# Products that nothing reads in the rank and message stages, and key spreads moved into one bank ahead of the sums

**Profile.** The page is one execution under the profiler, slowest core; times in us unless marked ns, Lnnn a source line. Parts: engine busy times, 40 slices in busy tenths (PEclk is TensorE's granted clock), DMA queues, the critical chain, the costliest instruction groups (busy, mean ns, idle before and its releaser), DMA issues. The chain is left out here.

```text
span 5637.5 us, 98689 instructions
## 1 busy us (share of the span) xinstructions
PE 4373.6 (78%) x23300; PEld 3467.8 (62%) x23300; DVE 3795.6 (67%) x12481; ACT 2765.4 (49%) x6177; POOL 3492.9 (62%) x3119
## 2 busy tenths in 40 slices
PE   7999777777757674999999978888888888888300
PEld 5777333333334443999999967777777777777300
DVE  5666777777756666989898946566556566656464
ACT  1221333333323332666666656666666666666375
POOL 1111777777777774555555557777777777777332
PEclk9999888888878886999999989999999999999655
DMA  5666100000057665999999955555555555555397
GB/s 159 201 201 192 16 9 9 9 9 9 8 127 193 189 186 156 367 354 370 359 368 362 350 137 122 119 121 121 120 120 122 121 122 121 121 121 120 85 394 281
DMA packets 721257, 940.50 MB, mean 167 GB/s; under 512 B 179231, under 2 KB 632856, under 8 KB 708704
## 3 DMA queue, kind: packets, MB, share of 16 engines
q0 software_dynamic: 183840, 376.08, 29.6%
q10 hardware_dynamic: 216893, 321.19, 15.9%
q1 hardware_dynamic: 320471, 242.66, 13.4%
HBM read 514.78 MB, written 425.15 MB: 167 GB/s over the span
## 5 line engine op out<-in xcount | busy, mean ns | idle before, releaser
L1189 PE MATMUL bank<-w0r,n_x1T 128*128 128x406 f32 x4704 | 904.2, 351 | 33.9 <-ACT n_pa L1237 31.3
L1189 PEld LDWEIGHTS bank<-w0r,n_x1T 128*128 128x128 f32 x4704 | 869.3, 190 | 57.4 <-ACT n_pa L1237 55.1
L1330 POOL DMA_INDIRECT out_x<-u_sums,u_row x392 | 673.1, 1717 | 238.0 <-issue 171.5
L1383 PE MATMUL bank<-u_h,w1r 128*108 128x512 f32 (+1 forms) x2646 | 747.1, 431 | 0.0
L1383 PEld LDWEIGHTS bank<-u_h,w1r 128*108 128x108 f32 (+1 forms) x2646 | 474.2, 187 | 144.0
L1065 POOL DMA_INDIRECT n_cg<-CT,n_last x392 | 449.2, 1146 | 177.0 <-issue 95.1
L1313 POOL DMA_INDIRECT u_pa<-PA,u_rows x392 | 442.8, 1130 | 167.0 <-issue 105.8
L681 POOL DMA_INDIRECT xg<-XP,m_src x392 | 437.4, 1116 | 128.3 <-issue 98.7
L1313 POOL DMA_INDIRECT u_pb<-PB,u_rows x392 | 433.4, 1106 | 119.5 <-issue 119.5
L576 PE MATMUL bank<-table,ohloT 128*128 128x392 f32 x784 | 424.8, 630 | 85.5 <-DVE rank L621 84.9
L1383 PE MATMUL bank<-w2r,u_h 108*128 108x256 f32 x3528 | 480.8, 281 | 0.2 <-DVE u_h L1574 0.2
(11 more groups left out here) (258 smaller groups left out, 10092.9 us busy)
## 6 DMA issues: line engine op xcount, KB each, us to landing
PA<-n_pa ACTq DMA_DIRECT2D x98, 816.0 KB
PB<-n_pb ACTq DMA_DIRECT2D x98, 812.0 KB
XP<-xps POOLq DMA_DIRECT2D x98, 528.0 KB, 4.1
CT<-ct ACTq DMA_DIRECT2D x98, 528.0 KB
n_xp<-XP SPq DMA_DIRECT2D x98, 528.0 KB
xin<-in_x SPq DMA_DIRECT2D x97, 512.0 KB, 4.9
n_x<-in_x SPq DMA_DIRECT2D x97, 512.0 KB, 9.8
out_x<-n_x ACTq DMA_DIRECT2D x97, 512.0 KB, 5.0
```

The costliest lines, as they stand in the source:

```text
L1189: o = nc.tensor.matmul(acc, xT[s][p][:, k, e], w0r[q][:, 2 * half + k, :], start=(n == 0), stop=(n == len(terms) - 1))
L1330: pool.indirect_dma_start(out=out, out_offset=bass.IndirectOffsetOnAxis(ap=si[s][:, j:j + 1], axis=0), in_=yo[s][:, j, :], in_offset=None, ...
L1383: o = nc.tensor.matmul(acc, a[p], b[q], start=(start and n == 0), stop=(stop and n == 2))
```

**Starting point.**

- median of 3 runs: 5650.26 us (5639.05 to 5652.9)
- the profiled execution: 5639.13 us, its span 5637.5 us
- TensorE (PE) busy: 4373.6 us, 78%
- VectorE (DVE) busy: 3795.6 us, 67%
- GpSimd (POOL) busy: 3492.9 us, 62%
- ScalarE (ACT) busy: 2765.4 us, 49%

**Reference program.**

```python
x_proj = (x @ lin_W.T).reshape(n, HEADS, OUT_DIM)
s_src = einsum('nhd,hd->nh', x_proj, att_src)
s_dst = einsum('nhd,hd->nh', x_proj, att_dst)
att = s_src[src] + s_dst[dst] + einsum('ehd,hd->eh', e_proj, att_edge)
att = where(att >= 0, att, 0.2 * att)
seg_max = segment_max(att, dst)
exps = exp(att - seg_max[dst])
alpha = exps / (segment_sum(exps, dst)[dst] + 1e-12)
out = segment_sum(x_proj[src] * alpha[:, :, None], dst) + bias
# then x = layernorm(x + out); a gated three-layer MLP over the edges, its
# mean by source node, and layernorm(x + mean) follow
```

**Change tried.** In the rank stage every tile gets three f32 products of 120 columns after its look-up, into the unused columns 392 to 511 of bank 1, with neither start nor stop. In the message stage every group gets three f32 products of 256 columns into bank 1, one ahead of the sums and two after `back`. `spread` now uses bank 0 alone, works one group ahead in place of two, waits for the selection of the group before, and stands ahead of the sums.

```diff
--- before.py
+++ after.py
@@ -487,6 +487,8 @@
                 oh_psum = B[3][:, 0:P // 2].bitcast(f16)
                 kb = (2, 7)
                 ub = (4, 5)
+                IDLE = 512 - 392
+                assert NT <= 392
                 eqj = alloc(ph, "eq", [P, P])
                 lkj = alloc(ph, "found", [P, NT])
                 cnt = [alloc(ph, f"earlier{s}", [P, G]) for s in range(2)]
@@ -575,6 +577,9 @@
                                 need(pe, r_rank, t - 1)
                                 nc.tensor.matmul(B[ub[b]][:, 0:NT], oT[b][:], tab[b][:], start=True, stop=True)\
                                     .then_inc(r_look, 1)
+                                for _ in range(3):
+                                    nc.tensor.matmul(B[1][:, 512 - IDLE:512], ident[:], ones[:, 0:IDLE],
+                                                     start=False, stop=False, skip_group_check=True)
                             pe.wait_ge(e_ld[s], 16 * (i + 1) + 16 * last)
                             need(pe, r_pay, g)
                             nc.tensor.transpose(B[6][:, 0:P], ein[s][:, :, :].rearrange("p t k -> p (t k)"), ident[:])\
@@ -654,6 +659,7 @@
             mf = alloc(ph, "m_max_f", [TH, P])
             mb = alloc(ph, "m_max_b", [TH, P])
             em = [alloc(ph, f"m_shifted{s}", [TH, 2, P]) for s in range(2)]
+            iden2 = alloc(ph, "m_idle", [P, 2 * P])
             sel = [alloc(ph, f"m_sel{s}", [P, G, P]) for s in range(2)]
             ct = [alloc(ph, f"ct{s}", [P, G, CW]) for s in range(2)]
             ds_ld, xg_ld, ct_st = sems("m_ds_loaded"), sems("m_x_gathered", RING), sems("m_ct_stored")
@@ -662,7 +668,7 @@
             m_em, m_eb, m_exp = sem("m_shifted"), sem("m_shifted_back"), sem("m_exp_and_max")
             m_lk = sem("m_logit_row")
             m_msg, m_sum, m_ct, m_ch = sem("m_msg"), sem("m_sum"), sem("m_ct"), sem("m_chain")
-            KB, LT, EB, SB = B[0:2], B[2], B[3], B[4:8]
+            KB, IB, LT, EB, SB = B[0], B[1], B[2], B[3], B[4:8]
             with nc.Block() as block:
                 @block.sync
                 def _(sp):
@@ -688,6 +694,7 @@
                 def _(dve):
                     c = Count(dve, m_ch)
                     c.did(nc.vector.memset(rf[:], 0.0))
+                    nc.vector.memset(iden2[:], 1.0)
                     c.wait()
                     base0, STEPS = c.n, 5
 
@@ -722,7 +729,7 @@
                         s = r % 2
                         dve.wait_ge(m_key, g + 1)
                         need(dve, m_sum, G * (g - 1))
-                        nc.vector.tensor_tensor(sel[s][:], KB[s][:].rearrange("p (t n) -> p t n", t=G),
+                        nc.vector.tensor_tensor(sel[s][:], KB[:].rearrange("p (t n) -> p t n", t=G),
                                                 ks[s][:, :, 0:1].to_broadcast([P, G, P]), ALU.is_equal).then_inc(m_sel, 1)
 
                     def message(g, r):
@@ -754,9 +761,9 @@
                 def _(pe):
                     def spread(g, s):
                         pe.wait_ge(m_ks, g + 1)
-                        need(pe, m_sel, g - 1)
+                        need(pe, m_sel, g)
                         for j in range(G):
-                            o = nc.tensor.transpose(KB[s][:, j * P:(j + 1) * P], ks[s][:, j, 0:1].to_broadcast([P, P]), ident[:])
+                            o = nc.tensor.transpose(KB[:, j * P:(j + 1) * P], ks[s][:, j, 0:1].to_broadcast([P, P]), ident[:])
                         o.then_inc(m_key, 1)
 
                     def turned(g, s):
@@ -787,13 +794,18 @@
                     def body(g, s, i, last):
                         if not late(g, 1):
                             turned(g + 1, 1 - s)
+                            spread(g + 1, 1 - s)
+                        idle(1)
                         sums(g, s)
                         if not late(g, 1):
                             back(g + 1, 1 - s)
-                        if not late(g, 2):
-                            spread(g + 2, s)
+                        idle(2)
+
+                    def idle(n):
+
+                        for _ in range(n):
+                            nc.tensor.matmul(IB[:, 0:2 * P], ident[:], iden2[:], start=True, stop=True)
                     spread(0, 0)
-                    spread(1, 1)
                     turned(0, 0)
                     back(0, 0)
                     groups(pe, body)
```

**Estimate beforehand.** GpSimd's issue of the indirect DMAs was taken to bound both touched stages, with TensorE's added products fitting below it. Nothing removed on GpSimd made the sum 0 us: 5651 us predicted, range 5635 to 5678.

**After the run.** Change in run time: +0.29%.

The changed kernel took 5658.05 us (median, 5651.87 to 5671.36) and the kernel before, on the same chips, 5643.18 us (5634.12 to 5652.9): a ratio of 1.0029, with a 95% interval of 1.0020 to 1.0038, so about 15 us slower. The profiled execution of the changed kernel has a span of 5653.5 us.

What follows compares the result with a forecast made beforehand.

Steps and rivals of the forecast that it cites:

- the sum behind it: Both touched stages: nothing is removed on GpSimd (POOL), so the change is 0 us, with a few of noise.
- the band: Whole kernel: a time within 0.3% of the kernel before, given a chance of 0.69.
- GpSimd's busy and issue time: Rank: 601.6 of 600 us, about 10.3 us a group; messages: 401.2 of 400 us, 5.7 us a group.
- twelve of 120 columns: Rank stage: 12 unread products a group add 4.1 us of TensorE, or about 3 at full clock.
- 9.3 to 9.5 us of TensorE a group of 10.3: Rank stage: TensorE's work with the added products at full clock stays below GpSimd's 10.3 us a group.
- three products at 1.5 to 2 us: Message stage: three 256-column products join some 4 us of TensorE a group, just within GpSimd's 5.7.
- The step that was wrong all the same: Both touched stages: nothing is removed on GpSimd, so the sum is 0 us.
- a delay within VectorE's slack: Message stage: moved spread delays the sums by under 1 us, inside the 1.7 us a group that VectorE waits.
- The rival that was named: Rank stage: clock does not rise, 11.6 us a group against 10.3, 120 us longer; 10 to 40 likelier; slower 0.20.

**Why the prediction was right, and what it left out.**

The forecast was no change that counts: nothing removed from GpSimd's work and nothing added, 5651 us in a range of 5635 to 5678, with within 0.3% the likeliest. The measured ratio is 1.0029 (1.0020 to 1.0038), 5658 us against 5643. That is in the range and just inside the band, but the sum behind it was right for the touched stages only. The 15 us came from a stage that it did not look at. That the total stayed within 0.3% is luck: the message stage gave back 0.15% that was not forecast either. And 5651 us lies nearer to 5658 than it deserves, since it starts from 5650, a median of three runs, where 15 runs gave 5643: 0 us were forecast and 15 measured.

**The main cause is one VectorE instruction.** The change fills the 128x256 tile that its message-stage products read, a fill of 0.27 us. That one fill, run once ahead of the message loop, makes the node stage, whose code and addresses are those of before, 1099.7 us long in place of 1069.0. With the tile and its fill alone the kernel took 5669 us against 5635; with the tile set aside and not filled 5639 against 5638; with another single VectorE instruction in the fill's place and no tile 5660 against 5638; and with the whole change on a tensor that was there anyway, so without the fill, 5630 against 5638. The node stage was 1087 to 1100 us in the five kernels with an added instruction and 1066 to 1074 in the six without.

**GpSimd's issue bounds both touched stages.** The prediction added up GpSimd's busy and issue time to all of the stretch, and that held: 601.4 of 600 us in rank after, the gathers still 0.97 + 0.30 us each, and 314.2 + 86.6 of 400 us in the messages. The rank products alone gave 5641 us against 5636, ratio 0.9998 (0.9988 to 1.0008; the ratios are not the quotients of the medians).

**What the products cost TensorE, and what the clock gives.** Forecast were 3 to 4.1 us for twelve of 120 columns and 9.3 to 9.5 us of TensorE a group of 10.3; measured were 192.0 us in 58 groups, 3.3 us, and 514 us busy, 8.8 us a group. In the messages three products at 1.5 to 2 us were forecast on top of some 4, so 5.5 to 6 us, at the edge of GpSimd's 5.7; measured were 1.7 us and 4.5 in all (322.66 us in 71 groups), since the rest became shorter too. The granted clock went from 0.84, a mixture of 1.2 and 2.4 GHz, to 1.00 once the products filled a part of the gaps in which TensorE had waited: in the 600 us of rank it was idle for 160 us before and for 86 after. The Trainium skill says that a lower clock is TensorE's resting state and that activity releases it ("TensorE: Matmul & The Clock Gate", The HAM clock gate); the trace agrees. It was worth nothing in time, since TensorE was not what GpSimd waited for. The whole change without the fill gained 0.17% (0.07 to 0.26), the moved spread alone 0.15% (0.05 to 0.24); between the two nothing clear of the noise is left for the products or the clock.

**The step that was wrong all the same** is the sum: nothing is removed on GpSimd, so nothing changes. It missed two things of opposite sign. The moved spread was priced as a delay within VectorE's slack, at 0. Alone it gained 0.15% (0.05 to 0.24): the message stage took 564.5 us in place of 570.6, and the mean gather issue 1099 ns in place of 1118. And the step took the list of touched stages for the list of stages that could move. The fill stands in the diff, and the sum has no term for it. Together, +0.42% for one instruction and -0.15% for spread make +0.27%, against +0.29% measured. That the two agree so well is partly chance: with the tile and its fill alone the loss was 0.60% (0.44 to 0.77), which makes +0.45%. The direct comparison is the change with and without its fill, +0.29% and -0.17%, so 0.46% for the fill.

**The rival that was named** was a clock that does not rise, with TensorE then at 11.6 us a group of rank against GpSimd's 10.3. The clock rose, and that rival plays no part.

**How one instruction does it.** Shown is that it does, that it needs no moved address (one more instruction without any tile did it, and the tile's room alone changed nothing), and that in VectorE's loop there, in one of its two groups, the 1024-column product of n_row starts some 50 ns later: in 46 of 49 such groups in each kernel with the instruction, in at most one in each without. A gap of some 50 ns behind n_den ahead of it goes the same way less strictly, 36 to 43 of 49 against 11 to 19. Shown too is that the groups then mostly follow in turns of 10.3 and about 11 us, while the DMA engines, full in both, move 354 GB/s in place of 363, and VectorE waits 50.2 us for the gathered rows in place of 36.4.

That the gaps come from where the loop now lies in VectorE's program, one instruction further on, is argued: an instruction that had run some 600 us earlier, with every engine brought together twice since (at the ends of the message and the joining stage), has little else to leave behind. The rival, that its running leaves something and not its place, is untested: no kernel was tried with two instructions, or with one put behind the loops. By the Trainium skill ("Runtime: NRT & Kernel Launch", Instruction fetch mechanics) programs are fetched in blocks ahead of use, the crossing of a block is mostly hidden, and a jump out of the window held costs a fetch; no run here shows blocks. What the traces show speaks against a fetch through the DMA queues for instructions: from 2300 to 3100 us these queues moved nothing in ten of the eleven kernels, with the short and with the long node stage, and one packet in the other, which has the short one.

How gaps of 0.1 us in two groups become 0.6 us, over 98 groups 31 us, is open as well. The gap is not enough by itself: with one instruction more and no tile, nine groups in a row in the last third came after 10.0 to 10.5 us, with the gap ahead of n_row there in every second one. TensorE, VectorE and the DMA engines are all near full in that stage, and a small shift seems to put transfers into each other's way, but no run separates that.

**A run that misled.** 240 counts at the head of TensorE's program made the kernel 0.24% slower, close to the loss. Its node stage was 1070 us, and 13 us lay in the first 590. Only the trace told the two apart.

**What to carry to other kernels.**

Filling TensorE's idle time raises its clock and the page's busy digits; it can buy time only in a stage that TensorE bounds, and here GpSimd's busy plus issue time adding up to the whole stretch said that it did not. When a change of some tenths of a per cent has to be explained, lay the lengths of all stages beside each other first, the untouched ones too. One pair of traces is not enough for that (the edge stage scattered by some 14 us, and no variant touches its code): compare a stage over all variants, and take the change apart down to the setup lines: a tile's fill can cost more than what it serves. Check with a variant that has the same work without that line before a good idea is thrown out.

**What the runs showed of the hardware.**

- One VectorE instruction more, ahead of the loops of the message, node and edge stages, made the node stage 18 to 30 us longer (1087.1 and 1098.9 us against 1069.0) and left the edge stage within its scatter; no address had to move. It is large beside the instruction's own 0.17 and 0.27 us.
- 96 more products written out in TensorE's program, or 240 semaphore counts, ahead of the same stage, did nothing of the kind: 1073.7 and 1070.2 us, against 1065.8 to 1069.0 in the other four kernels without the VectorE instruction.
- An indirect DMA of 128 rows held GpSimd for 0.97 to 0.99 us and 0.30 us ahead of the next in rank, whatever TensorE did; in the messages the mean was 1099 to 1123 ns, and the long ones of 1.4 to 1.8 us overlapped with VectorE's 1.23 us product of 1024 columns (all 35 of them from 1700 to 1900 us before). That the product holds them up is not tested.
- 240 semaphore counts at the head of TensorE's program delayed the kernel by 13 us although that engine had 19 us to wait there: its first product began at 38.0 us in place of 19.5.
